# First mixer: four reorderings of the work of a round over eight chunks

**Trace summary.** One profiled execution on the slowest core, in us unless ns is written; L12 is line 12 of the kernel. 1 busy time (PEld: TensorE's weight loads), 2 busy tenths in 40 slices (PEclk: granted clock), 3 DMA queues, 4 the chain that ended last, 5 costly groups with the idle time before them and its releaser, 6 DMA issues.

```text
span 1425.6 us, 18323 instructions
## 1 busy us (share of the span) xinstructions
PE 1139.0 (80%) x5466; PEld 849.5 (60%) x5466; DVE 1077.6 (76%) x3265; ACT 819.9 (58%) x1335; POOL 143.5 (10%) x114
## 2 busy tenths in 40 slices
PE   4688888789999754899998889998562745499998
PEld 2377777676777543677765667776341423266775
DVE  6658677757887777687775478877998989678875
ACT  1224334437888710688881178888654635278886
POOL 4334354320000100000001000001000000000000
PEclk9858678859999955899998999999765657599999
DMA  4210000000000010000001000000000000000000
GB/s 102 12 34 1 1 0 0 1 1 1 1 1 1 9 26 0 1 1 1 1 1 34 0 1 1 1 1 1 0 0 0 0 1 0 0 1 12 11 7 17
DMA packets 15196, 10.17 MB, mean 7 GB/s; under 512 B 12267, under 2 KB 13852, under 8 KB 15108
## 3 DMA queue, kind: packets, MB, share of 16 engines
q1 hardware_dynamic: 15108, 9.12, 3.3%
HBM read 7.15 MB, written 1.57 MB: 6 GB/s over the span
## 4 chain that ended last, share of the span: by engine, by line
PE 45%; DVE 32%; issue 14%; ACT 7%; POOL 2%; DMA 0%; ACTq 0%; DVEq 0%; POOLq 0%; SPq 0%
PE PS L490 5%; PE PS L492 4%; PE PS L491 4%; PE PS L1394 4%; PE PS L1391 4%; PE PS L1392 4%; PE PS L1354 3%; DVE arena_r L1380 3%; ACT PS L1370 2%; PE PS L471 2%; PE PS L875 2%; DVE stage L440 2%; ACT oc L1340 1%; DVE T L1408 1%; PE PS L1613 1%
## 5 line engine op out<-in xcount | busy, mean ns | idle before, releaser
L1380 DVE TENSOR_TENSOR arena_r<-PS,arena_r 128x512 fp32r<-128x512 f32 x384 | 259.1, 685 | 93.1 <-ACT arena_r L1375 89.8
L1370 ACT ACTIVATE PS<-PS,b 128x512 f32<-128x512 f32 x384 | 252.7, 658 | 106.2 <-PE PS L492 96.7
L1375 ACT ACTIVATE arena_r<-PS 128x512 fp32r<-128x512 f32 x384 | 229.3, 597 | 12.1
L1391 PE MATMUL PS<-arena_r,w2h 128*96 128x512 f32 x384 | 153.3, 399 | 0.0
L1394 PE MATMUL PS<-arena_r,w2h 128*96 128x512 f32 x384 | 152.0, 396 | 0.0
L1392 PE MATMUL PS<-arena_r,w2l 128*96 128x512 f32 x384 | 151.8, 395 | 0.0
L1408 DVE SCALAR_TENSOR_TENSOR T<-PS,gout,T 128x96 f32<-128x96 f32 x480 | 118.6, 309 | 36.1 <-PE PS L1354 34.8
L490 PE MATMUL PS<-xh,w1h 96*128 96x512 f32 x192 | 86.0, 448 | 15.4 <-DVE arena_r L1380 15.4
L1340 ACT ACTIVATE oc<-PS,b 96x512 f32<-96x512 f32 x128 | 86.4, 675 | 8.1 <-PE PS L1394 8.1
L490 PE MATMUL PS<-arena_r,w1h 96*128 96x512 f32 x192 | 81.9, 427 | 8.1 <-DVE arena_r L1380 8.1
L596 POOL TENSOR_TENSOR w1l<-arena,w1h 96x1536 fp32r<-96x1536 f32 x4 | 13.8, 3440 | 682.5 <-ACT w2h L590 682.5
(11 more groups left out here) (305 smaller groups left out, 2535.0 us busy)
## 6 DMA issues: line engine op xcount, KB each, us to landing
arena<-in_L_ffn_w_dram SPq DMA_DIRECT2D x8, 576.0 KB, 5.6
arena<-in_x_dram SPq DMA_DIRECT2D x4, 384.0 KB, 6.3
out_dram<-arena SPq DMA_DIRECT2D x8, 192.0 KB, 2.0
arena<-arena SPq DMA_DIRECT2D x24, 16.0 KB, 2.9
arena<-in_L_conv_conv_w_dram SPq DMA_DIRECT2D x1, 324.0 KB, 3.3
arena<-in_L_conv_w_qkv_dram SPq DMA_DIRECT2D x1, 108.0 KB
w1raw<-in_L_conv_w_qkv_dram SPq DMA_DIRECT2D x1, 108.0 KB, 2.4
arena<-in_L_ffn_b_dram SPq DMA_DIRECT2D x4, 6.0 KB
```

The costliest lines, as they stand in the source:

```text
L1370: act.activation(PS[:, k % 3, :], PS[:, k % 3, :], ACT.Gelu, bias=b1[:, l, k:k + 1]).then_inc(s.gelu_done, 1)
L1375: act.activation(hidh[:, k % (DEPTH + 1), :], PS[:, k % 3, :], ACT.Copy).then_inc(s.hi_done, 1)
L1380: engine.tensor_tensor(hidl[:, kk, :], PS[:, k % 3, :], hidh[:, kk, :].bitcast(F32), ALU.subtract).then_inc(s.lo_done, 1)
L1391: pe.matmul(o, w2h[:, k, :], hidh[:, kk, :], start=(j == 0), stop=False)
```

**Timings so far.**

| what | value |
|---|---|
| median of 3 runs | 1444.82 us |
| lowest and highest run | 1422.58 and 1447.73 us |
| profiled execution, its own time | 1427.37 us |
| its span | 1425.6 us |
| busy PE, DVE, ACT, POOL, share of the span | 80%, 76%, 58%, 10% |
| first and last softmax start of the first mixer (L975) | 73.9 and 292.1 us |
| busy PE, DVE, ACT, POOL in 200 to 220 us | 18.23, 15.70, 8.34, 11.25 us |
| granted TensorE clock in 20 us slices, 180 to 300 us | 0.83, 0.66, 0.88, 0.86, 0.99, 0.50 |

**Computes.**

```python
def _L0_conv_ref(x, w_qkv, b_qkv, w_proj, b_proj, bias_table, rel_idx):
    ...
    qkv = xw @ w_qkv.T + b_qkv            # xw: windows x 64 tokens x 96 channels
    qkv = qkv.reshape(-1, L, 3, h, d).transpose(2, 0, 3, 1, 4)
    q, k, v = (qkv[0], qkv[1], qkv[2])
    attn = jnp.einsum('nhld,nhmd->nhlm', q, k) * scale
    bias = bias_table[rel_idx.reshape(-1)].reshape(L, L, h).transpose(2, 0, 1)
    attn = jax.nn.softmax(attn + bias[None], axis=-1)
    out = jnp.einsum('nhlm,nhmd->nlhd', attn, v).reshape(-1, L, Cc)
    out = out @ w_proj.T + b_proj
    ...
x = x + _L0_conv_ref(_ln_c(x), ...)
t = _to_tokens(x)
t = t + _L0_ffn_ref(_ln_t(t), ...)
```

**Modification.** In round c:

- DVE makes the first low part of K before the third softmax of the chunk (p = 2), the second between that softmax and the average of pair 3 of chunk c-1, and the third after that average. Before, all three came after the average.
- PE turns chunk c+2 ahead of the values of pair 2 instead of after the turned result of pair 1. It now waits for the copy of result 0 and for the update of x instead of the copy of result 1.
- The turned result of pair 1 (the second result) moves into the next round on PE and ACT, ahead of the values of pair 3; in the last chunk it stays.
- POOL splits chunk c+2 before the subtraction of pair 1 of chunk c+1 instead of after it.

```diff
--- before.py
+++ after.py
@@ -883,7 +883,6 @@
             need(pe, s.l0_aor, i)
             if p == 1:
                 pe.wait_ge(s.t_done, NCH + c)
-            if p == 2:
                 pe.wait_ge(s.x_hi, taken)
             pe.transpose(PS[0:C, TR, 0:P], ao[:, p % 2, :], ident[:, :]).then_inc(s.l0_aot_ready, 1)
 
@@ -897,14 +896,14 @@
             def body(b, first, last):
                 for j in range(2):
                     c, tail, more, ahead = 2 * b + j, not (first and j == 0), not (last and j), not last
-                    taken = NCH if last else c + 2
                     l0_turn(pe, c, 0)
                     l0_scores(pe, c, j, 2)
                     if tail:
-                        l0_values(pe, c - 1, 1 - j, 3)
                         if last and j:
                             pe.wait_ge(s.x_lo, 1)
-                        l0_result(pe, c - 1, 2, taken)
+                        l0_result(pe, c - 1, 1, NCH + 1 if last and j else c + 2)
+                        l0_values(pe, c - 1, 1 - j, 3)
+                        l0_result(pe, c - 1, 2, 0)
                     if more:
                         l0_k_tensor(pe, c + 1, 1 - j)
                         l0_v_tensor(pe, c + 1, 1 - j)
@@ -931,14 +930,16 @@
                         turn_back(pe, c - 1, 1 - j, TR)
                     if more:
                         l0_scores(pe, c + 1, 1 - j, 1)
-                    l0_values(pe, c, j, 2)
-                    l0_result(pe, c, 1, 0)
                     if more:
-                        pe.wait_ge(s.l0_aor, 4 * c + 2)
+                        pe.wait_ge(s.l0_aor, 4 * c + 1)
+                        pe.wait_ge(s.t_done, NCH + c)
                         if ahead:
                             turn_chunk(pe, c + 2, j, 0).then_inc(s.turned, 1)
                         else:
                             ffn_first_turn(pe, 0)
+                    l0_values(pe, c, j, 2)
+                    if not more:
+                        l0_result(pe, c, 1, 0)
 
             turn_chunk(pe, 0, 0, 0).then_inc(s.turned, 1)
             pe.wait_ge(s.consts, 1)
@@ -958,7 +959,7 @@
             body(B - 1, False, True)
             c = NCH - 1
             l0_values(pe, c, 1, 3)
-            l0_result(pe, c, 2, NCH)
+            l0_result(pe, c, 2, 0)
             l0_result(pe, c, 3, 0)
             l0_project(pe, c, 1, 6 * NCH)
             pe.wait_ge(s.l0_aor, 4 * c + 4)
@@ -1043,12 +1044,15 @@
                     if ahead:
                         norm_stats(st, c + 2, c + 2)
                         norm_rstd(st, 1e-6)
+                    if more:
+                        l0_k_low(dve, c + 1, 0)
                     l0_softmax(dve, c, 2)
+                    if more:
+                        l0_k_low(dve, c + 1, 1)
                     if tail:
                         l0_average(dve, c - 1, 3)
                     if more:
-                        for g in range(NG):
-                            l0_k_low(dve, c + 1, g)
+                        l0_k_low(dve, c + 1, 2)
                         l0_take_values(dve, c + 1, 1 - j)
                     else:
                         late = Steps(dve, s.late_steps, 0, 0)
@@ -1154,6 +1158,7 @@
                     l0_take_turned(act, c, 0)
                     l0_exp_scalar(act, c, 1)
                     if tail:
+                        l0_take_result(act, c - 1, 1 - j, 1)
                         l0_take_result(act, c - 1, 1 - j, 2)
                     if more:
                         for g in range(NG):
@@ -1175,11 +1180,12 @@
                     l0_take_turned(act, c, 3)
                     if more:
                         l0_exp_scalar(act, c + 1, 0)
-                    l0_take_result(act, c, j, 1)
                     if ahead:
                         l0_take_chunk(act, c + 2, j)
                     elif more:
                         ffn_first_high(act, 0)
+                    else:
+                        l0_take_result(act, c, j, 1)
 
             l0_take_chunk(act, 0, 0)
             bias_scalar(act)
@@ -1225,9 +1231,10 @@
                     l0_subtract(pool, c, 3)
                     if more:
                         l0_subtract(pool, c + 1, 0)
-                        l0_subtract(pool, c + 1, 1)
                     if ahead:
                         l0_split_chunk(pool, c + 2, j)
+                    if more:
+                        l0_subtract(pool, c + 1, 1)
 
             l0_split_chunk(pool, 0, 0)
             for g in range(NG):
```

**After the run.** Change in run time: +2.0%.

The kernel became slower: 1448.47 us median of 12 runs (1442.95 to 1456.77) against 1425.28 us median of 12 runs of the kernel before (1415.06 to 1451.42), a ratio of 1.0196, 95% interval 1.0162 to 1.0231. So it is slower, and whether by more or less than 2% stays open. The ratio leaves out five runs of the kernel before that took 1444 us or more (in the runs beside the experiments such executions had a mean granted clock of 0.83 to 0.84, as against 0.82 to 0.83 in every run of the changed kernel); by the medians alone it is 1448.47 / 1425.28 = 1.016.

A forecast was written before the change was run, and what follows sets the result against it. The first mixer was taken as bound by its chain of waits, no engine being full. Seven rounds gaining 1.1 us each, about 8 us, came off a point between lowest run and median: 1430 us, range 1408 to 1444.

The forecast's parts named there:

- starting point: Level between the lowest earlier run and the median, from which the 8 us came off; earlier runs scatter by 25 us.
- The wait for K: PE idles 1.70 us before the third group of K; with DVE's low part ahead of the softmax it follows at once.
- The turn's wait for ScalarE: PE idles 1.39 us before turning the next chunk, until ACT copies the second result; this wait was to go.
- The delay of the values: Values of pair 2 start behind the turn, so the average and softmax behind them come some 1.3 us later.
- a round lasts as long as its chain of waits: First mixer, eight rounds, one every 28.2 us: no engine is full, so waits set the length of a round.
- The stretch from the second to the fourth softmax: Scores before the fourth softmax no longer wait for PE; it starts about 1.1 us earlier, the 1.3 us lost already included.
- the gain of 1.1 us a round: Net gain of each mixer round from the earlier fourth softmax; seven rounds give about 8 us, 0.5% of the time.
- seven equal rounds: The sum took seven mixer rounds at 1.1 us gain each, about 8 us.
- The other side, as named: Delayed values and average hold up each softmax, K gives nothing back: 9 us, about 1454 us; slower by over 2%: 0.03.

**Why the prediction was wrong.**

The prediction was 1430 us, between 1408 and 1444: 8 us less than a starting point of 1438 us between the runs known then. The kernel took 1448.5 us and was slower than before, by 2.0% (1.6 to 2.3%). The twelve runs beside it put the kernel before at 1425.3 us, so the starting point was 13 us too high as well.

**Main cause.** TensorE ran at 1.2 GHz through some 27 of 34 us in three of the mixer's seven rounds; from 76 to 292 us its mean granted clock was 0.64, against 0.76 before. From the fourth softmax of a chunk to the first of the next, the middle stretch of a round, the same instructions take 8.1 us at clock 1.00 and 13.6 us at 0.50, in both kernels, and the new order has more rounds of the long kind: 67.5 us in seven rounds before, 83.6 after. Of the 23.9 us that the seven rounds grew by in the profiled executions, this is 16.1; a longer chain of waits behind it is 9.6, and the stretch ahead of it gave 1.8 back. Two runs show that the clock is the cause and not a companion. With 21 matmuls a round added whose results nobody reads, the changed kernel held its clock at 1.00 in five rounds of seven and took 1418.0 us, 30 us less. With 10 of them, ahead of the third scores alone, it took 1423.6 us, though the chain of waits stayed as late as it was (46.4 us in its seven last stretches, 46.8 without them).

**What brings the low clock.** The clock falls in the rounds of both orders; how long it stays down differs. In the kernel before, in the round that starts at 199.7 us, it fell at 201 us, behind TensorE's pause of 1.39 us ahead of the turn, and stayed at 0.50 for 13.5 us, which ended before the fourth softmax. In the changed kernel the turn of the next chunk stands ahead of the values. The values, then the average, then the next softmax come later by it, TensorE pauses 1.45 us before the scores that wait for this softmax, and the clock stays down for some 27 us. With the turn alone put back behind the values the kernel took 1419.7 us: the clock fell in another pause, of 1.58 us, and was back after some 10 us. Filling the pause of 1.45 us alone also took the loss away: the clock fell behind a pause of 1.31 us and was back after 6 to 7 us in most rounds. The early turn is not enough by itself: with the low parts of K put back in their old place, and the turn, the second result and the split left as changed, the middle stretches took 67.9 us in all, nearly as before (67.5), and the kernel 1440.5 us. Nor are the early low parts of K: alone in the old order they left the time at 1425.4 us. So the additional long stretches come with both together. Why the clock then stays down longer is not shown.

**What was right.** The wait for K: the third group of K follows the second without a pause, where it had waited 1.7 us. The turn's wait for ScalarE: 1.39 us became 0.19. The delay of the values, put at 1.3 us a round: the stretch from the first softmax to the second grew from 4.37 to 5.79 us.

**The step that failed.** "PE, DVE and ACT hand small pieces to each other, so a round lasts as long as its chain of waits" was costed with the matmul times of one round of 28.2 us, which ran at clock 1.00 behind its fourth softmax. They were taken as fixed for all seven rounds, though those of the kernel before already lasted 27.4 to 34.4 us, the longest two with this stretch at clock 0.50. In the profiled round of the kernel after, the middle stretch ran at 0.50 and TensorE was busy 13.61 of 13.61 us: no longer a chain of waits but an engine at its limit.

**A term that was mis-sized.** The stretch from the second to the fourth softmax was to shrink from 15.73 to 13.3 us, 2.4 us, of which 1.3 were to pay for the later values and 1.1 to be the gain of a round. It took 14.64 us, 1.1 us less instead of 2.4, which no more than covers the 0.7 to 1.4 us lost per round behind the values. With 21 unread matmuls a round in the pauses and the clock at 1.00 it took 12.2 us, yet the round was then no shorter than that of the old order with 36 in its own pauses (both 26 us). So no run shows the gain of 1.1 us a round at the full clock either.

**A part left out.** The prediction counted seven equal rounds. In the seventh the early turn is the feed-forward part's first, and TensorE waits 6.10 us for its normalisation on VectorE; the values wait behind it. The stretch from the first softmax to the second grew there from 10.10 to 12.79 us, once, and was 10.09 us with the turn put back.

**The other side, as named.** The prediction's way to a slower time was the late values and average with no return from K, 9 us, 1454 us. The delay is real, 9.6 us over the mixer, but the stretch that holds K gave 5.6 us back over the first six rounds (and lost 3.8 in the seventh). The 16.1 us of the middle stretch, which decided, were in neither sum. That 1454 us lies near the measured 1448.5 is luck: it starts from 1444.8 us, not from 1425.3.

The split on POOL was not tried by itself, and neither was the late second result.

**What to carry to other kernels.**

A small wait of TensorE can cost more than its length, since the clock may fall behind it: read the granted clock for each stretch of a loop, in more than one round, before matmul durations from it are put into a sum, and look what the same stretch takes at either level. A change that moves pauses about without removing them can change how long the clock stays low. In this loop of many small matmuls, unread matmuls put into the pauses were a quick test of whether the clock is the cost, and a gain in themselves: with 36 of them a round the order of before took 1412.9 us instead of 1425.3.

**What the runs showed of the hardware.**

The clock can stay low with TensorE fully busy. These are windows of the kernel after in one round; each line gives the window, its length, the busy time of PE, weight load, DVE, ACT and POOL with the number of records, the granted clock, and the DMA share and rate.

```profile
234.00:240.00 6.00, 4.36 (x38) 3.95 (x37) 3.65 (x10) 2.84 (x7) 2.82 (x3) 1.00 0.00 0
241.00:248.00 7.00, 5.23 (x23) 4.71 (x23) 5.14 (x17) 2.42 (x6) 0.94 (x2) 0.50 0.00 0
248.00:268.00 20.00, 20.00 (x90) 18.81 (x91) 11.22 (x28) 6.69 (x11) 8.00 (x5) 0.50 0.00 0
```

The clock falls some 2 us after the pause of 1.45 us (237.45 to 238.90), two more pauses follow, and then TensorE has work for 20.00 of 20.00 us at 0.50. Three rounds in a row had this form, 34.0 us each. In the changed kernel with the turn alone put back behind the values, the same K, V and scores followed the fall, and the clock was up again after some 10 us. What makes the difference these runs don't show.

The Trainium skill, "TensorE: Matmul & The Clock Gate", section "What's actually happening", says that the low clock is the default and that activity releases it. The falls behind pauses of 1.31 to 1.58 us agree with it; the 20 us without a release do not follow from busy time as the profile counts it, and here the measurement decides.

The rounds pay for a fall and a rise again and again: the half clock took over 6 us of a round of 27.4 us in the changed kernel with 10 unread matmuls ahead of the third scores, and some 27 us of 34.0 us without them. The same page of the Trainium skill, section "HAM oscillation — how this bites in real kernels", tells of a kernel that pays for the fall and the rise again in each tile.
